# A four-layer graph network: one gather for a tile's four rows, and another order of the work before the edge passes

## The diff under test

Prologue: the host also hands in the four arrays of edge data side by side (`rows`, 2 KB a tile). The kernel copies them to `o_rows` in DRAM, and 7 gathers take what 28 took. The 7 gathers of `dst` for the table of sums (`rel_t`) go, with their passes and transposes, between barriers 5 and 6. x and w0 are loaded at the start; TensorE makes the transposes of x and the first product before the table transposes, ScalarE evicts both. SyncE issues the loads of the edge network's weights and of the slot tiles between the stores of the first product, and VectorE converts the weights between barrier 2 and the first edge pass. Between barriers 5 and 6 the attributes are loaded before the q stores, and the segment marks, that followed barrier 6, are made ahead of it.

```diff
# SyncE
+            sp.dma_start(o_all, A["rows"]).then_inc(S("rows_made"), 16)
+            sp.wait_ge(S("x_zero"), 1)
+            ... x and w0 loaded here, ahead of barrier(sp, 1, order_known)
...
             for w in range(NW):
                 sp.wait_ge(S("xw_out"), w + 1)
                 sp.dma_start(xw_v[w], p2_o[w % 2]).then_inc(S(f"st_xw{w % 2}"), 16)
+                if w < S10:
+                    for j in range(2):
+                        coefficients(j, w)
+                elif w < S10 + 2:
+                    if w == S10:
+                        sp.wait_ge(S("w2_zero"), 1)
+                    small_network(w - S10)
+                elif w == S10 + 2:
+                    sp.wait_ge(S("tiles_known"), 1)
+                    sp.dma_start(d_tile.rearrange("(b p) -> p b", p=P), own_t[:, :], allow_slow_non_contiguous=True
+                                 ).then_inc(S("st_tile"), 16)
+                elif w == NW - 1:
+                    sp.wait_ge(S("st_tile"), 16)
+                    sp.dma_start(tile_row[0:1, :], d_tile.rearrange("(o n) -> o n", o=1)).then_inc(S("st_tile"), 16)
+            sp.wait_ge(S("ld_w"), 160)
+            barrier(sp, 1)
...
# SyncE, between barriers 5 and 6: x, segments and p8_sh, and then
+            for w in range(NW):
+                sp.wait_ge(S("q_out"), w + 1)
+                sp.dma_start(q_v[w], p8_qo[w % 2][:, 0:OK]).then_inc(S(f"st_xw{w % 2}"), 16)
# GpSimd
+            pool.wait_ge(S("rows_made"), 16)
             pool.wait_ge(S("tiles_known"), 1)
-            def row_gathers(table):
...
+            for j in range(NBLK):
+                pool.indirect_dma_start(out=p1_g4[:, j * 4 * P:(j + 1) * 4 * P], out_offset=None, in_=o_all,
+                                        in_offset=bass.IndirectOffsetOnAxis(ap=p1_qti[:, j:j + 1], axis=0)
+                                        ).then_inc(S("g_rows"), 16)
+            pool.wait_ge(S("g_rows"), 16 * NBLK)
             barrier(pool, 1)
...
             barrier(pool, 5)
+            with pool.If(is_unsorted(pool)):
+                own_rows(o_dst)
+            with pool.Else():
+                own_rows(A["dst"])
             barrier(pool, 6)
# TensorE
+            pe.wait_ge(S("ld_x"), 48)
+            x_transposes(0)
+            first_product(0)
+            first_product(1)
+            pe.wait_ge(S("cnt"), 1)
+            mm(ps[:, 0, 0:P], ones[:, :], p1_dg).then_inc(S("cnt_mm"), 1)
+            for w in range(2, NW):
+                first_product(w)
+            pe.wait_ge(S("xw_out"), NW)
+            pe.wait_ge(S("tab_in"), 1)
+            for c_ in range(NBLK):
+                tr(psf[:, c_ * P:(c_ + 1) * P], p1_gw[:, (c_ * 4 + 3) * P:(c_ * 4 + 4) * P])
+            for j, t in enumerate((p1_key, p1_lo, p1_x)):
...
             barrier(pe, 1)
             barrier(pe, 2)
...
# between barriers 5 and 6, in the loop of the q products
+                if w == NW - 5:
+                    pe.wait_ge(S("tab_in"), 2)
+                    for c_ in range(NBLK):
+                        last = tr(psf[:, 3072 + c_ * P:3072 + (c_ + 1) * P], own_f[:, c_ * P:(c_ + 1) * P])
+                    last.then_inc(S("tab_tr"), 1)
# ScalarE, ahead of its evictions of the first product
+            for w in range(NW):
+                act.wait_ge(S("xT_tr"), w + 1)
+                nc.scalar.activation(xT[:, w * P:(w + 1) * P], ps[0:D, w % 4, 0:P], ACT.Copy).then_inc(S("xT_out"), 1)
# VectorE: the conversion (c_a, c_b, w1h, w1l, w2h, w2l, b2r) moves from between barriers 5 and 6 to here
             barrier(dve, 2)
+            dve.wait_ge(S("ld_c"), 16 * (2 * S10 + 10))
+            L(V.tensor_copy(c_a[:, :], p8_c))
...
```

More of the change, by code:

```diff
@@ L59 @@
 XC = 5
+ST_AT = 18000
 def build(nc, A, out_dram, dump=None):
@@ L85, in build @@
         d_v = dram("d_v", (P, NTR, OK))
-        o_rows = {n: dram("o_" + n, (NTR, P), f32 if n == "edge_weight" else i32) for n in _ROWS}
+        o_all = dram("o_rows", (NTR, 4 * P), i32)
+        o_rows = {n: o_all[:, j * P:(j + 1) * P] for j, n in enumerate(_ROWS)}
+        o_dst = dram("o_dst_rows", (NTR, P), i32)
         o_cols = {n: dram("o_" + n + "_cols", (P, NT), i32) for n in ("dst", "src")}
@@ L106, in build @@
         win_i = sb("win_i", [P, NQ + 1], i32)
+        own_w = sb("own_w", [P, NBLK])
+        own_t = sb("own_t", [P, NBLK], i32)
         tile_row = sb("tile_row", [1, NSP], i32)
@@ L125, in build @@
         ones_r = sb("ones_r", [P, P], f32r)
+        p8_b1 = sb("p8_b1", [P, 1])
         r_area = sb("r_area", [P, U * 4 * D + U * P], f32r)
@@ L263, in build @@
         p1_qti = c.take(NBLK, dt=i32)
-        p1_w = c.take(NBLK)
         p1_o = c.take(NBLK)
         p1_t = c.take(NBLK)
-        p1_ti = c.take(NBLK, dt=i32)
-        p1_gd = c.take(NSP, dt=i32)
-        p1_g = {n: c.take(NSP, dt=(f32 if n == "wgt" else i32)) for n in ("dst", "src", "typ", "wgt")}
+        p1_g4 = c.take(4 * NSP, dt=i32)
+        p1_g = {n: p1_g4.rearrange("p (b c e) -> p b c e", c=4, e=P)[:, :, j, :] for j, n in enumerate(("dst", "src", "typ"))}
+        p1_gw = p1_g4.bitcast(f32)
         p1_f = c.take(NSP)
@@ L277, in build @@
         p1_x = c.take(NSP)
+        assert c.at <= ST_AT
+        c.at = ST_AT
+        p8_c = c.take(XC * 2 * OK)
+        p8_w1 = c.take(P)
+        p8_w2 = c.take(2 * OK)
+        p8_b2 = c.take(2 * OK, rows=64)
+        assert c.at <= 20000
         c = Cut()
@@ L321, in build @@
         cc = c.at
[L322 to L325, removed]
         p8_att = [c.take(U * P) for _ in range(2)]
@@ L336, in build @@
         c.at = max(c.at, SC_END)
[L337 to L340, removed]
+        lg = c.take(NT * H2)
+        own = Cut()
+        own.at = c.at - NT * H2
+        own_i = own.take(NSP, dt=i32)
+        own_f = own.take(NSP)
+        own_a = own.take(NSP)
+        own_b = own.take(NSP)
         sg_i = p8_kv[:, 0:SCL].bitcast(i32)
@@ L382, in _ @@
                 sp.dma_start(p0_i[j], flat[j:j + NT * P].rearrange("(p c) -> p c", p=P)).then_inc(S("ld_order"), 16)
+            sp.dma_start(o_all, A["rows"]).then_inc(S("rows_made"), 16)
+            sp.wait_ge(S("x_zero"), 1)
+            sp.dma_start(x[:, 0:NW - 1, :], A["x"][0:(NW - 1) * P, :].rearrange("(w p) d -> p w d", p=P)
+                         ).then_inc(S("ld_x"), 16)
+            sp.dma_start(x[0:LAST, NW - 1, :], A["x"][(NW - 1) * P:N, :]).then_inc(S("ld_x"), 16)
+            sp.dma_start(w0[:, :, :], A["L0_gnn_W"].rearrange("r f o -> f r o")).then_inc(S("ld_x"), 16)
             barrier(sp, 1, order_known)
             with sp.If(is_unsorted(sp)):
+                sp.wait_ge(S("rows_made"), 16)
                 for n in _ROWS:
@@ L390, in _ @@
                 for n in _ROWS:
-                    sp.dma_start(o_rows[n][NT:NTR, :], p0_pad[n]).then_inc(S("so_st"), 16)
-                sp.wait_ge(S("so_st"), 16 * 4)
+                    sp.dma_start(o_rows[n][NT:NTR, :], p0_pad[n].bitcast(i32)).then_inc(S("so_st"), 16)
+                sp.dma_start(o_dst[NT:NTR, :], p0_pad["dst"]).then_inc(S("so_st"), 16)
+                sp.wait_ge(S("so_st"), 16 * 5)
                 with sp.Fori(0, NT // U) as b:
@@ L412, in _ @@
                             for j, n in enumerate(_ROWS):
-                                v = (p0_r2 if n == "edge_weight" else r2i)[:, D + S10 + j:D + S10 + j + 1]
+                                v = r2i[:, D + S10 + j:D + S10 + j + 1]
                                 sp.dma_start(o_rows[n][ds(i, 1), :].rearrange("o e -> e o"), v
                                              ).then_inc(S("so_st"), 16)
+                                if n == "dst":
+                                    sp.dma_start(o_dst[ds(i, 1), :].rearrange("o e -> e o"), v
+                                                 ).then_inc(S("so_st"), 16)
                                 if n in o_cols:
                                     sp.dma_start(o_cols[n][:, ds(i, 1)], v).then_inc(S("so_st"), 16)
-                        sp.wait_ge(S("so_st"), i * 128 + (16 * 4 + 128))
+                        sp.wait_ge(S("so_st"), i * 144 + (16 * 5 + 144))
                         hold(sp)
@@ L446, in _, with coefficients, small_network @@
                 sp.dma_start(gam[:, j, :], A[n].partition_broadcast(P)).then_inc(S("ld_w"), 16)
[L447 to L453, removed]
-            xw_v = d_xw.rearrange("(w p r) o -> w p (r o)", p=P, r=R)
+            xw_v = d_xw.rearrange("(w p r) o -> w p (r o)", p=P, r=R)
+            def coefficients(j, s):
+                n = ("L2_gnn_Cqk", "L2_gnn_Cv")[j]
+                if s < S9:
+                    half, at = 64 * (s % 2), (s // 2) * 2 * OK + j * OK
+                    sp.dma_start(p8_c[half:half + D, at:at + OK], A[n][:, s, :]).then_inc(S("ld_c"), 16)
+                else:
+                    at = (XC - 1) * 2 * OK + j * OK
+                    sp.dma_start(p8_c[D:P, at:at + OK], A[n][:, S9 - 1, :]).then_inc(S("ld_c"), 16)
+            def small_network(j):
+                n = ("k", "v")[j]
```

(146 more changed lines are left out.)

17 lines of the change are left out of this document (3 added, 14 removed).

## The computation

```python
# layer 0: relational sum
XW  = einsum('nf,rfo->rno', X, W)                 # 8 relations
Y   = segment_sum(XW[etype, src] * A[:, None], dst)
# layer 1: softmax over nodes, 4 heads
s   = sum(einsum('nd,hde->nhe', h, Wh) * h[:, None, :], -1) / 8
out = elu(segment_sum(h[src][:, None] * softmax(s, 0)[src][..., None], dst).reshape(n, -1) @ weight)
# layer 2: equivariant attention
wk, wv = mlp2(edge_features, k...), mlp2(edge_features, v...)       # the edge network
k = tensor_product(x[src], edge_sh, wk, Cqk); v = tensor_product(x[src], edge_sh, wv, Cv)
alpha = segment_softmax(sum(q[dst] * k, per head)); out = batch_norm(x @ W_self + segment_sum(v * alpha) @ W_out)
# layer 3: graph convolution with self loops, dinv[row] * dinv[col]
```

## The kernel as it stood

| | |
|---|---|
| median of 3 runs | 4838.62 us (4826.46 to 4844.49) |
| the profiled execution | 4822.44 us, span 4820.7 us |
| PE, PEld, DVE busy | 4063.9, 3435.1, 3651.0 us |
| ACT, POOL busy | 1614.7, 2716.9 us |
| mean granted clock of TensorE | 0.943 |
| HBM read, written | 305.79, 101.50 MB |

### Its profile

How to read it: one execution, slowest core, us unless ns; L and a number is a source line. 1 busy time by engine, 2 the same in 40 slices (tenths; PEclk the granted TensorE clock), 3 DMA queues, 4 the chain that set the end, 5 groups by cost and what they waited for, 6 DMA issues and landing times. The chain is left out here.

```text
span 4820.7 us, 103229 instructions
## 1 busy us (share of the span) xinstructions
PE 4063.9 (84%) x28691; PEld 3435.1 (71%) x28717; DVE 3651.0 (76%) x7854; ACT 1614.7 (33%) x3492; POOL 2716.9 (56%) x2509
## 2 busy tenths in 40 slices
PE   1887777777759859999999999999999994777667
PEld 0444444445539759999999999999999993566532
DVE  4577777777765549999999999999999988776631
ACT  0222223333314325444444544444454441000000
POOL 3577777777710047777777777777777761000000
PEclk9899999999989879999999999999999996988778
DMA  2111111222235334333233222222222221433235
GB/s 55 64 31 44 44 57 58 71 71 77 84 31 201 134 94 81 81 83 83 79 83 83 81 81 83 82 79 83 83 81 82 82 65 55 123 112 111 79 146 193
DMA packets 283745, 408.25 MB, mean 85 GB/s; under 512 B 68415, under 2 KB 173823, under 8 KB 277152
## 3 DMA queue, kind: packets, MB, share of 16 engines
q1 hardware_dynamic: 204224, 299.15, 18.7%
q0 software_dynamic: 79456, 108.36, 11.0%
HBM read 305.79 MB, written 101.50 MB: 84 GB/s over the span
## 5 line engine op out<-in xcount | busy, mean ns | idle before, releaser
L1388 PE MATMUL ps<-area 128*128 128x391 bf16 (+5 forms) x8681 | 1488.8, 311 | 388.2 <-DVE area L1059 193.5
L1388 PEld LDWEIGHTS ps<-area 128*128 128x128 bf16 (+1 forms) x8706 | 1031.7, 158 | 843.2 <-DVE area L1059 284.9
L655 POOL DMA_INDIRECT area<-d_x,src_t x784 | 845.7, 1079 | 559.3 <-DVEq L163 320.8
L638 POOL DMA_INDIRECT area<-d_xw,xwi_t x880 | 925.5, 1052 | 320.0 <-issue 222.5
L661 POOL DMA_INDIRECT area<-d_q,dst_t x784 | 882.1, 1125 | 238.9 <-issue 238.9
L1388 PE MATMUL ps<-c_a,xh 128*128 128x256 f32 x3920 | 965.8, 281 | 0.0
L750 ACT ACTIVATE xh<-ps 128x640 fp32r<-128x640 f32 x784 | 554.1, 707 | 1156.5 <-PE ps L1392 1040.3
L1392 PE MATMUL ps<-ident,area 128*128 128x128 f32 (+2 forms) x4744 | 687.3, 276 | 184.5 <-DVE area L1030 69.4
L1388 PE MATMUL ps<-c_b,xh 128*128 128x256 f32 x3136 | 778.8, 281 | 0.0
L1388 PEld LDWEIGHTS ps<-c_a,xh 128*128 128x128 f32 x3920 | 739.5, 189 | 0.0
L1392 PEld LDWEIGHTS ps<-ident,area 128*128 128x128 f32 (+2 forms) x4744 | 557.9, 145 | 190.3 <-DVE area L1030 69.7
(11 more groups left out here) (299 smaller groups left out, 4417.2 us busy)
## 6 DMA issues: line engine op xcount, KB each, us to landing
area<-d_adj SPq DMA_DIRECT2D x50, 1562.5 KB, 6.5
area<-d_v SPq DMA_DIRECT2D x220, 256.0 KB, 2.6
area<-in_edge_attr SPq DMA_DIRECT2D x392, 128.0 KB
d_v<-area SPq DMA_DIRECT2D x196, 256.0 KB
d_adj<-area SPq DMA_DIRECT2D x50, 782.0 KB, 3.3
area<-d_xw,xwi_t POOLq DMA_INDIRECT x880
area<-d_x,src_t POOLq DMA_INDIRECT x784
area<-d_q,dst_t POOLq DMA_INDIRECT x784, 3.0
```

Source lines behind the costliest of these rows:

```text
L638: pool.indirect_dma_start(out=p3_msg[i % RM], out_offset=None, in_=d_xw, in_offset=bass.IndirectOffsetOnAxis(ap=xwi_t[:, i:i + 1], axis=0) ...
L655: pool.indirect_dma_start(out=p8_xg[t % G], out_offset=None, in_=d_x, in_offset=bass.IndirectOffsetOnAxis(ap=src_t[:, t:t + 1], axis=0)).t ...
L1388: return nc.tensor.matmul(out, lhsT, rhs, start=start, stop=stop, **kw)
```

## Expected

The prediction took two chains of waits, prologue and pause, to pass their savings to the end, edge passes unchanged: 61 - 5 + 31 = 87 us saved, giving 4752 us, range 4728 to 4782; faster by over 0.5% 0.95.

## Measured

Change in run time: -2.2%.

The changed kernel takes 4728.58 us (median of 4 runs, 4724.09 to 4735.55) against 4841.33 (4826.46 to 4844.49): ratio 0.9782, 95% interval 0.9765 to 0.9799. That is 113 us less, where 87 were forecast; the time lies 23 us under the forecast of 4752 and only 0.6 us above the lower end of the stated range of 4728 to 4782. The two profiled executions are 97.5 us apart (4820.7 and 4723.2); the profiled one of before, 4822.44 us, was shorter than each of its timed runs.

The account below looks back on a forecast made before the run.

Parts of the forecast that it names:

- the two stretches: Prologue up to the first gather of products, and pause before the second edge pass: 61 and 31 us saved.
- Seven wide gathers: Prologue: seven gathers of wider rows need about 10, perhaps 15 us; exposed index passes about 12; tables ready near 65 to 70.
- SyncE's 30 weight loads of 0.6 us: Prologue: loads between the stores hold them up; transposes and product end near 84, first gather near 97 instead of 158.
- The conversion ahead of the first edge pass: Before the first edge pass's sum: the weights' conversion, 5.5 us of VectorE, now stands there and gives back 5 us.
- The pause shrinks by 31 us: Before the second edge pass: weights and conversion gone, attribute load (14 us) ahead of q stores; barrier near 1712, 31 us saved.
- The sum, 87 us: Whole kernel: 61 saved in the prologue, 5 given back, 31 saved in the pause; 87 us, 1.8%.
- The strongest way to the other side: Long passes over 880 and 784 tiles run 2.5% slower, ending at 4843 us; within 0.5% 0.04, slower 0.01.

## Afterwards

### Why the prediction was right, and which of its steps missed

The main cause of the 2.2%: the first product, 25 tiles of TensorE work and stores, no longer waits for the tables of indices. With the product put back behind the tables and nothing else changed, the first gather of the first edge pass came at 140.3 us instead of 88.8, and the kernel took 4789.04 us instead of 4728.58. The second cause: the loads and the conversion of the edge network's weights are gone from the pause before the second edge pass. With them alone put back there, the pause was 70.8 us instead of 46.4 and the kernel took 4766.76 us.

The direction was forecast rightly, and the two stretches too. The size was too small: 87 us against 113 by the medians. The time lies 23 us under the forecast one and only 0.6 us inside the range, and that much is luck: the four runs of the changed kernel spread from 4724.09 to 4735.55 us, across the range's end at 4728.

- Both stretches are bare chains of waits, and what leaves them leaves the end. Right: 69.3 us of the prologue and 26.5 us of the pause make 95.8 of the 97.5 us by which the spans differ. The second edge pass took 2302.9 and 2301.4 us, as forecast.
- Seven wide gathers need 10 to 15 us, then 12 us of index passes, tables ready at 65 to 70. Right: 12.7 and 13.3 us, ready at 65.2. It matters little, though: the transposes wait for the product until 75.9. With 28 separate gathers in place of the 7, tables were ready at 78.7 and the first gather moved by 1.6 us, about as much as between two traces of the same kernel (88.8 and 90.3). Where the product comes behind the tables, earlier tables do count: in that run the first gather was still 17.8 us earlier than before the change (140.3 against 158.1). The Trainium skill (DMA: Bandwidth & Descriptors, Rules for kernel authors) advises to coalesce many small transfers into one large transfer. Here the merged gathers brought the tables 13.5 us forward, and the chain hardly noticed, since another path was the longer one.
- SyncE's 30 weight loads of 0.6 us, put between the stores, would hold the product up and end it near 84, and the first gather would come at 97. This step failed: the product ended at 75.9 and the first gather came at 88.8, so 69.3 us went from the prologue and not 61. Without those loads the product ended no earlier (last store issued at 76.6 against 75.9). The product needs 1.71 us a tile (ScalarE's evictions follow one another at 0.60 us busy and 1.11 idle, waiting for TensorE), and a store and two loads are issued in about that time (1.78 us from one store to the next). The product did get longer, though: its stores took 41.6 us before and 52.5 now, and ScalarE waited 19.7 us for stores to land against 3.7. These waits fall beside the row gathers and behind the store of the slot tiles; without the weight loads they were 22.1 us.
- The conversion ahead of the first edge pass gives back 5 us. This step failed: it gave back about nothing. GpSimd's gathers may run eight ahead, which takes some 10 us, so 5.5 us of VectorE vanish: no gather waited for a buffer, and the hundredth came as long after the first as before. Done four times, the conversion made the ninth gather 12 us late, and the delay was still 13 us at gather 180, since GpSimd issues the gathers of this pass one behind the other and has no slack to make it up.
- The pause shrinks by 31 us, with the q stores queued behind the attribute load. The mechanism was right, the size 4.5 too large: 26.5. The pause was to last 41 us and lasted 46.4: the load was issued 4.4 us behind the store of x, the first buffer of q came free 15.8 us later (14 were reckoned for the load), and the last q store was issued 24.6 us after that. ScalarE waited 12.90 us for the first q stores, and they lasted 37.9 us. With the stores ahead of the load the pause was 47.0 us against 46.4: load and stores take one behind the other, and their order is worth nothing. The Trainium skill (DMA: Bandwidth & Descriptors, Queues, rings and completion order) states that each DMA engine consumes descriptors of a ring in their order. The 12.90 us agree with it.
- The sum, 87 us, was short because 8 us of held-up product and 5 of conversion didn't come, while the pause gave 4.5 less: 87 + 8.3 + 5 - 4.5 makes the 95.8 us of the two stretches. The strongest way to the other side, long passes slowed by 2.5%, didn't happen in the changed kernel: its first pass took 1279.9 us against 1283.2.

Explained in part only: in four of the experiments the first edge pass took 3.7 to 19 us longer than in the changed kernel (1283.6 to 1299.3 us where it should be the same), one of them with an edit that comes only after it. GpSimd's 880 gathers, which set the pace of that pass, took 5.7 to 16.4 us more in these traces, and in one, 12 us more came behind the last gather at a granted clock of 0.61 instead of 0.78; why is open. So the experiments are judged by their stages, and totals within 20 us of each other tell little.

### What to carry to other kernels

Before shortening a chain, ask what runs beside it afterwards: once product and tables overlapped, only the longer one, the product, counted, and 21 gathers less were worth 1.6 us, which is within the scatter. One-off work of an engine is best put where its partner can fill buffers ahead; here it was free up to that lead (eight gathers, 10 us) and paid in full beyond, because the partner was the one that set the pace. Loads that depend on nothing belong in a stretch where the issuing engine waits anyway, such as between stores that another engine paces.

### What the runs showed that I had not expected

A store of 3.5 KB in single words seems to hold up the stores behind it; it was not tried alone. The slot tiles, 896 words from 128 partitions, are stored at 50.27 us; the product's store behind it lets ScalarE go on only at 58.83, after 7.67 us. With the product behind the tables the same store was issued at 110.35, and ScalarE waited 9.23 us, until 122.57, beside no row gathers. DMA page of the changed kernel from 20 to 80 us, 40 slices of 1.5 us, GB/s moved:

```profile
GB/s 346 146 34 24 311 138 197 213 204 189 145 149 197 213 121 308 159 384 384 378 324 201 14 7 10 7 61 153 262 122 120 164 175 175 175 171 143 122 102 0
```

From 53 to 59 us the engines move 7 to 14 GB/s. In the kernel before, the same store was issued at 35.74 us and SyncE's next issue came at 44.24:

```profile
35.74 0.38 SPq L448 DMA_DIRECT2D d_slot_tile<-area  x1
...
44.24 0.24 SPq L450 DMA_DIRECT2D tile_row<-d_slot_tile  x1
```

GpSimd's first row gather of before, ready to go since about 35.7 us, came right after it, at 44.80; in the changed kernel, with the store elsewhere and the branch ahead of the gathers gone, it came at 39.26, about 1 us after its indices. Which of the two held it wasn't tried.

The first product ran mostly at TensorE's lower level: the granted clock was 0.50 of full speed, 1.2 of 2.4 GHz, between 39.2 and 65.2 us, as it was in the kernel before between 118.0 and 154.4 us. A matmul took 0.87 us (15.72 us for 18) against 0.86 (36.20 for 42). So overlapping it didn't make a matmul faster; it only hid it. The rows are one of before and two of after:

```profile
118.00:154.40 36.40, 36.20 (x42) 13.21 (x42) 0.00 (x0) 12.64 (x23) 0.00 (x0) 0.50 0.40 154
39.20:65.20 26.00, 17.17 (x20) 5.39 (x19) 12.85 (x14) 5.57 (x10) 6.98 (x7) 0.50 0.69 183
65.20:88.80 23.60, 16.66 (x42) 9.29 (x41) 5.90 (x14) 3.98 (x7) 1.73 (x2) 0.57 0.22 82
```

The columns are the stretch and its length, the busy us (and instructions) of PE, PEld, DVE, ACT and POOL, then the granted clock, the DMA share and GB/s. In the last row TensorE is on the product and the table transposes for 16.66 of 23.6 us, and the clock is 0.57.
